# Transformer layer on one core: attention scores computed in 32-row strips of TensorE, the strips built through DRAM, the layer norms on GpSimd

### Which function is being tuned?

```python
q = (ln(x) @ Wq + bq).reshape(B, S, 16, 8).transpose(0, 2, 1, 3)   # k, v alike
q, k = apply_rope(q, rope), apply_rope(k, rope)
scores = jnp.einsum('bhqd,bhkd->bhqk', q, k) / math.sqrt(8)
out = jnp.einsum('bhqk,bhkd->bhqd', softmax(scores), v)
x = x + out.transpose(0, 2, 1, 3).reshape(B, S, 128) @ Wo + bo

xf = ln(x)
gates = sigmoid(xf @ Wg); vals, idx = top_k(gates, 2); vals = vals / vals.sum(-1)
shared = silu(xf @ Ws1) * (xf @ Ws3) @ Ws2
routed = sum over the two experts of vals * (silu(xf @ We1) * (xf @ We3) @ We2)
x = x + (shared + routed) / 3
```

### Which lines change?

Each group of four heads is laid out in QT with one head per strip of 32 partitions: 24 rows (three products of 8 channels) of queries and keys, and two more rows for the maxima. A unit or head is now two matmuls of 256 columns over 24 or 26 rows of one strip; the unit of a pair lies two strips from its head. The strips are made by six stores to DRAM and four loads back, and the two maxima rows come in eight small transfers where there were four. Masked keys (KZ) and the token copies are gone. Both norms are applied on GpSimd instead of ScalarE, with their small steps; the values are evacuated on ScalarE without their bias, which goes into the output's bias. The pipeline begins one iteration earlier, all iterations are unrolled, the zero-fill of the scatter buffers moves from iterations 9 to 11 to iterations 1 to 3, and buffers that shared memory in the expert stage now have their own. The number of expert tiles and the iteration of the first routing stay.

```diff
+LEAD = 3
+NQ = 4
+NV = 5
+NROW = 3 * DH
+KA = NROW
...
-            return (0 <= i + 2 < NB, 0 <= i + 1 < NB, 0 <= i < NB, 0 <= i - 1 < NB, 0 <= i - 2 < NB)
...
+            return (0 <= i + LEAD < NB, 0 <= i + 1 < NB, 0 <= i < NB, 0 <= i - 1 < NB, 0 <= i - 2 < NB)
+
+        def run(iteration):
+            for i in range(-LEAD, NB + 2):
+                iteration(i)
...
+            def maxima_in(i):
+                sp.wait_ge(mts_ok, i + 1)
+                for g in range(G):
+                    for l in range(2):
+                        at = NROW + l
+                        sp.dma_start(QT[at:at + 32 * (J - 1) + 1:32, i % NQ, 0, g, :].bitcast(F32),
+                                     MT[8 * g + 4 * l:8 * g + 4 * l + 4, :].bitcast(F32)).then_inc(sh_ok[g], 16)
+            def rows_out(f):
+                def store(v, side, r):
+                    dst = qk_rows[f % 2][side].rearrange("j w g t -> j (w g) t")[:, G * DH * r:G * DH * (r + 1), :]
+                    sp.dma_start(dst, HL[:, f % 2, v, :].bitcast(F32)).then_inc(row_st[f % 2], 16)
+                if f >= 2:
+                    for j in range(J):
+                        sp.wait_ge(qk_ld[f % 2][j], 16 * (f // 2))
+                sp.wait_ge(hi_ok, f + 1)
+                store(0, 0, 0)
+                store(0, 0, 2)
+                store(2, 1, 0)
+                store(2, 1, 1)
+                sp.wait_ge(lo_ok, f + 1)
+                store(1, 0, 1)
+                store(3, 1, 2)
+            def strips_in(f):
+                sp.wait_ge(row_st[f % 2], 16 * 6 * (f // 2 + 1))
+                if f < NQ:
+                    sp.wait_ge(setup_dve, 2 + f)
+                else:
+                    sp.wait_ge(sb_ok, (f - NQ + 1) * H)
+                for j in range(J):
+                    src = qk_rows[f % 2][:, j].rearrange("a w g t -> w a (g t)")
+                    dst = QT[32 * j:32 * j + NROW, f % NQ, :, :, :].rearrange("p a g t -> p a (g t)").bitcast(F32)
+                    sp.dma_start(dst, src).then_inc(qk_ld[f % 2][j], 16)
...
-                        sp.dma_start(QK[KA:KB, ph, 0, g, :].bitcast(F32), MT[8 * g:8 * g + 8, :].bitcast(F32)).then_inc(sh_ok[g], 16)
...
-                    def stack(g, r):
-                        q, k = ((0, 2), (1, 2), (0, 3))[r]
-                        sp.dma_start(QK[32 * r:32 * r + 32, pf, :, g, :].bitcast(F32),
-                                     flat[32 * g:32 * g + 32, q:k + 1:k - q, :].bitcast(F32)).then_inc(qk_ok[g], 16)
...
+                if i in ZERO_AT:
...
+            def apply(b, dst, r, n, done):
+
+                for a in range(TT):
+                    last = pool.tensor_scalar(dst[:, a, :], X[:, b * TT + a, :], r[:, a:a + 1], n[:, a:a + 1],
+                                              ALU.mult, ALU.subtract)
+                last.then_inc(done, 1)
...
+                pool.tensor_tensor(n[:, :], m[:, :, 0:1].rearrange("p a o -> p (a o)"), r[:, :], op=ALU.mult).then_inc(done, 1)
...
-            def pad_keys(f, pf, g):
-                pool.wait_ge(qk_ok[g], 16 * STACKS * (f + 1))
-                pool.tensor_tensor(KZ[:, pf, g, 0, :], QK[:, pf, 1, g, :].bitcast(F32),
-                                   mask(0).broadcast_to([P, S]), op=ALU.mult)
-                for j in range(1, J):
-                    last = pool.tensor_scalar(KZ[:, pf, g, j, :], QK[:, pf, 1, g, :].bitcast(F32),
-                                              mask(j), 1.0, ALU.mult, ALU.mult)
-                last.then_inc(kz_ok, 1)
-            def keep_tokens(t):
-                pool.wait_ge(xf_ok, t + 1)
-                pool.tensor_copy(XF[:, bass.ds(t * S, S)], xf)
-                pool.tensor_copy(XN2[:, tiles(t), :], xn2).then_inc(keep_ok, 1)
...
+                def values_evac():
+                    if f == 0:
+                        act.wait_ge(setup_pool, 3)
+                    act.wait_ge(v_ok, f + 1)
+                    if f >= NV:
+                        act.wait_ge(pv_ok, (f - NV + 1) * G)
+                    act.activation(VX[:, f % NV, :, :, 0:DH],
+                                   ps[:, PM, 0:S].rearrange("p (a h d) -> p a h d", a=TT, h=H),
...
-                dve.tensor_scalar(v[:, :], m[:, :, 1:2].rearrange("p a o -> p (a o)"), EPS, None, ALU.add)
-                dve.tensor_scalar(n[:, :], m[:, :, 0:1].rearrange("p a o -> p (a o)"), -1.0, None,
-                                  ALU.mult).then_inc(done, 1)
...
-                    dve.tensor_tensor(VX[:, pf, :, :, 0:DH],
-                                      ps[:, PM, 0:S].rearrange("p (a h d) -> p a h d", a=TT, h=H),
-                                      brow[:, 0:1, :].rearrange("p o (h d) -> p o h d", h=H)
...
-                    hp, qt = u // 2, u % 2
-                    dve.tensor_reduce(MX[:, qt, 2 * hp:2 * hp + 2],
-                                      ps[:, SA + u % 2, :].rearrange("p (h k) -> p h k", h=2),
+                    dve.tensor_reduce(MX[:, :, h], ps[:, SA + u % 2, :].rearrange("p (q k) -> p q k", q=TT),
                                       op=ALU.max, axis=AX.X).then_inc(mx_ok, 1)
...
-                def unit(u):
+            def iteration(i):
+                front, maxima, scores, tail, gates = stages(i)
+                f, a, t, gt = i + LEAD, i + 1, i - 1, i - 2
+                def unit(s):
                     if not maxima:
                         return
-                    a = i + 1
-                    if u % G == 0:
-                        pe.wait_ge(kz_ok, a * G + u // G + 1)
-                    n = a * H + u
-                    if dyn or n >= 2:
-                        pe.wait_ge(mx_ok, n - 1)
-                    hp, qt = u // 2, u % 2
-                    g, j = hp // 2, 2 * (hp % 2)
-                    mm(ps[:, SA + u % 2, :], QK[0:KA, pa, 0, g, qt * P:(qt + 1) * P],
-                       KZ[0:KA, pa, g, j:j + 2, :], start=True, stop=True).then_inc(sa_ok, 1)
-                def head(slot):
-                    if not (tail if slot < J else scores):
+                    h = G * (s // G) + (s + 2) % G
+                    g, j = h // G, h % G
+                    if s < G:
+                        pe.wait_ge(qk_ld[a % 2][j], 16 * (a // 2 + 1))
+                    if a * H + s >= 2:
+                        pe.wait_ge(mx_ok, a * H + s - 1)
+                    lo = 32 * j
+                    for k in range(TT):
+                        last = mm(ps[:, SA + s % 2, k * S:(k + 1) * S],
+                                  QT[lo:lo + KA, a % NQ, 0, g, k * P:(k + 1) * P],
+                                  QT[lo:lo + KA, a % NQ, 1, g, :], start=True, stop=True)
+                    last.then_inc(sa_ok, 1)
+                def head(s):
+                    if not (tail if s < J else scores):
                         return
-                    b, h = (t, H - J + slot) if slot < J else (i, slot - J)
-                    pb = (ph - 1) % NBUF if slot < J else ph
-                    n = b * H + h
-                    if h % J == 0:
-                        pe.wait_ge(sh_ok[h // J], (b + 1) * 16)
-                    if dyn or n >= 3:
+                    b, h = (t, H - J + s) if s < J else (i, s - J)
+                    n, g, j = b * H + h, h // J, h % J
+                    if j == 0:
+                        pe.wait_ge(sh_ok[g], 32 * (b + 1))
+                    if n >= 3:
                         pe.wait_ge(ex_ok, n - 2)
-                    g, j = h // J, h % J
-                    for kt in range(TT):
-                        last = mm(ps[:, SB + (pb + h) % 3, kt * S:(kt + 1) * S],
-                                  KZ[0:KB, pb, g, j, kt * P:(kt + 1) * P], QK[0:KB, pb, 0, g, :],
-                                  start=True, stop=True)
+                    lo = 32 * j
+                    for k in range(TT):
+                        last = mm(ps[:, SB + n % 3, k * S:(k + 1) * S],
+                                  QT[lo:lo + KB, b % NQ, 1, g, k * P:(k + 1) * P],
+                                  QT[lo:lo + KB, b % NQ, 0, g, :], start=True, stop=True)
                     last.then_inc(sb_ok, 1)
+                def pair(s):
+                    unit(s)
+                    head(s)
...
-                unit(0); head(0)
+                if i == -LEAD:
+                    output_bias()
+                pair(0); maxima_rows()
                 if scores:
                     front_tokens()
-                unit(1); head(1); maxima_rows(); heads(2)
-                unit(2); head(2); unit(3)
+                pair(1); heads(2)
+                pair(2); pair(3)
                 if scores:
                     queries()
-                head(3); unit(4)
+                pair(4)
                 if scores:
                     keys()
-                head(4)
+                pair(5)
                 if scores:
                     values()
-                unit(5); head(5)
-                unit(6); head(6)
-                unit(7); heads(3); head(7)
-                unit(8); head(8)
```

(246 more changed lines are left out.)

610 lines of the change are left out of this document (266 added, 344 removed).

### Where does the old version spend its time?

How to read it: one execution, slowest core, us unless ns; L and a number is a source line. 1 busy time by engine, 2 the same in 40 slices (tenths; PEclk the granted TensorE clock), 3 DMA queues, 4 the chain that set the end, 5 groups by cost and what they waited for, 6 DMA issues and landing times. The chain is left out here.

```text
span 578.3 us, 11457 instructions
## 1 busy us (share of the span) xinstructions
PE 490.3 (85%) x3270; PEld 339.4 (59%) x3270; DVE 383.5 (66%) x988; ACT 287.5 (50%) x701; POOL 342.1 (59%) x535
## 2 busy tenths in 40 slices
PE   3689999999999998997995976757999999997920
PEld 2346777666767775775764643434666666664620
DVE  5588999989899997885997724415444444672451
ACT  2017676777667775774773663112545454542200
POOL 5766668786678766774680176716770077602773
PEclk9659999999999998998997996958999999998975
DMA  4612211332223326735220011112442245413232
GB/s 143 158 26 56 58 36 36 77 84 58 53 61 83 82 45 166 193 79 146 45 57 1 4 47 34 52 56 80 136 129 83 79 123 132 127 55 94 71 90 64
DMA packets 61858, 46.24 MB, mean 80 GB/s; under 512 B 7408, under 2 KB 57840, under 8 KB 61808
## 3 DMA queue, kind: packets, MB, share of 16 engines
q1 hardware_dynamic: 57712, 37.22, 25.3%
q0 software_dynamic: 4096, 8.40, 5.2%
HBM read 15.97 MB, written 16.52 MB: 56 GB/s over the span
## 5 line engine op out<-in xcount | busy, mean ns | idle before, releaser
L762 DVE TENSOR_REDUCE MX<-ps 128x2 f32<-128x512 f32 x256 | 168.4, 684 | 31.9 <-PE ps L1026 29.2
L516 ACT ACTIVATE PR<-ps 128x512 f32<-128x512 f32 x256 | 146.4, 596 | 80.1 <-PE ps L1043 78.8
L1026 PE MATMUL ps<-KZ,QK 96*128 96x512 f32 x256 | 121.0, 479 | 15.0 <-DVE MX L762 10.2
L1043 PE MATMUL ps<-QK,KZ 104*128 104x256 f32 x512 | 115.4, 310 | 8.5 <-DMA QK<-MT 7.0
L1043 PEld LDWEIGHTS ps<-QK,KZ 104*128 104x128 f32 x512 | 91.6, 194 | 41.2 <-issue 17.3
L385 POOL DMA_INDIRECT PR<-ys,SLOT x64 | 60.7, 949 | 76.2 <-issue 45.7
L416 POOL TENSOR_SCALAR KZ<-QK,cst 128x256 fp32r<-128x256 f32 x192 | 89.2, 483 | 0.0
L1278 PE MATMUL ps<-up_raw,tok 128*128 x156 | 81.8, 607 | 0.0
L368 POOL DMA_INDIRECT xs<-XN,SLOT x64 | 61.8, 966 | 33.4 <-issue 18.8
L945 DVE COPY tok<-ps 128x256 f32<-128x256 f32 x78 | 33.0, 423 | 65.3 <-PE ps L1289 62.6
L996 PE MATMUL ps<-PR,VX 128*32 128x256 f32 x1024 | 70.4, 393 | 1.3 <-ACT PR L516 0.9
(11 more groups left out here) (115 smaller groups left out, 725.7 us busy)
## 6 DMA issues: line engine op xcount, KB each, us to landing
QK<-HL SPq DMA_DIRECT2D x192, 64.0 KB, 2.1
xs<-zero SPq DMA_DIRECT2D x6, 832.0 KB, 6.5
HL<-xs SPq DMA_DIRECT2D x26, 192.0 KB, 2.6
ys<-late SPq DMA_DIRECT2D x26, 192.0 KB
up_raw<-in_w_up SPq DMA_DIRECT2D x9, 256.0 KB, 2.7
out<-X SPq DMA_DIRECT2D x8, 256.0 KB, 2.4
dn_raw<-in_w_down SPq DMA_DIRECT2D x9, 128.0 KB, 2.5
QK<-MT SPq DMA_DIRECT2D x64, 8.0 KB
```

Source lines behind the costliest of these rows:

```text
L516: act.activation(PR[:, h % 8, :, :], ps[:, SB + (pb + h) % 3, :].rearrange("p (a t) -> p a t", a=TT), ACT.Exp, scale=SCALE).then_inc(ex_ok, 1)
L762: dve.tensor_reduce(MX[:, qt, 2 * hp:2 * hp + 2], ps[:, SA + u % 2, :].rearrange("p (h k) -> p h k", h=2), op=ALU.max, axis=AX.X).then_inc ...
L1026: mm(ps[:, SA + u % 2, :], QK[0:KA, pa, 0, g, qt * P:(qt + 1) * P], KZ[0:KA, pa, g, j:j + 2, :], start=True, stop=True).then_inc(sa_ok, 1)
L1043: last = mm(ps[:, SB + (pb + h) % 3, kt * S:(kt + 1) * S], KZ[0:KB, pb, g, j, kt * P:(kt + 1) * P], QK[0:KB, pb, 0, g, :], start=True, sto ...
```

### How fast was the old version?

| | us |
|---|---|
| time, median of 3 runs (range) | 580.98 (580.52 to 581.06) |
| the profiled execution, its own time | 580.12 |
| its span in the profile | 578.3 |
| PE busy in the span | 490.3 (85%) |
| DVE busy | 383.5 (66%) |
| ACT busy | 287.5 (50%) |
| POOL busy | 342.1 (59%) |

### Did it help?

The edit cost 14.6% of the run time.

| | us |
|---|---|
| before, median of 4 runs (range) | 580.99 (580.52 to 581.06) |
| changed, median of 4 runs (range) | 670.88 (661.78 to 682.0) |
| ratio, 95% interval | 1.146 (1.135 to 1.157) |
| the profiled execution of the changed kernel | 682.0, span 680.0 |

The changed kernel is 90 us slower by the medians. The ratio is that of the fast runs alone, the two of 661.78 and 669.45 us against those before. The kernel no longer repeats itself: its four runs spread over 20 us, with a mean granted clock of 0.755 to 0.789.

A forecast was written before the change was run, and what follows sets the result against it. TensorE was taken to set the attention stage's pace, with VectorE close behind. From 581 us, 28 us for some 14 sequences and 2 us more come off, giving 551 us, between 532 and 577.

The forecast's parts named there:

- the full clock of the old trace: Attention stage: between 100 and 200 us TensorE sets the pace, busy 96.60 us at full clock, VectorE 90.40 us.
- The cost of a sequence at full clock: Attention stage: a sequence falls from 19.05 to 17.0 us, 2.0 us less; some 14 sequences count, 28 us.
- one saving: Attention pairs on TensorE: overlapping row strips take at least 0.13 us off 0.90 us per pair, 2.1 us a sequence.
- their weight loads as the limit: Attention pairs: with streams halved, four weight loads of 192 ns instead of three limit a pair, about 0.77 us.
- VectorE's work: Attention stage: 17.2 us per sequence, less 0.42 us for values and about 0.9 us of norm steps, leaves 15.9 us.
- Waits for the maxima: Attention stage: eight small transfers for the maxima may cost up to 0.3 us a sequence.
- The start: Pipeline filling: relieving GpSimd of masks, busy 18.62 of 20 us, about pays for one more iteration and the DRAM trip.
- The strongest way to the slower side: Attention: strips do not overlap, pairs stay 0.90 us, 0.3 us a sequence and 4 us filling added: 589 us; slower 0.10.

### Why was the prediction wrong?

The prediction was 551 us, 30 us faster, with 532 to 577 as its range; the kernel took 670.9 us, 90 us slower.

**Main cause: the granted TensorE clock.** The changed kernel's scores contract over 24 and 26 rows in place of 96 and 104, and on so few rows TensorE stays at half clock for long, although it is busy almost without a pause. The kernel before, with nothing altered but its contraction cut to 32 rows, went from 581 to 830.5 us; TensorE was busy 100.00 us of 100 at a clock of 0.50, where it had 1.00. In the changed kernel 13 of 14 sequences have a mean clock of 0.50 to 0.94, and the 14 took 342.0 us in place of 262.7. Behind a wait of 2.48 us it ran 62 us at 0.50, busy 60.39 of them; the kernel before had its full clock back within 8 us of a wait of 4.1. An estimate from these numbers: 14 sequences of 17.05 us, their length at full clock, would be 239 us; of the 103 us above that some 30 are waits for the maxima and most of the other 73 are low clock. The forecast took the full clock of the old trace over to a new kind of matmul. That is the step that failed.

**The cost of a sequence at full clock came out by luck.** The forecast was 17.0 us in place of 19.05, from one saving: a unit and a head together would cost TensorE 0.77 us in place of 0.90, with their weight loads as the limit. With the zero-fill moved back, and in another run with heads that do not wait for the maxima, there are undisturbed sequences of the new layout at full clock, both of 17.05 us; at half clock such a sequence took 28.26 us.

But two errors cancel in it. From start to start a pair went from 0.66 to 0.43 us, which is 10.5 to 7.0 us a sequence where 2.1 us less was forecast, since the weight loads of different strips overlap as well and are no limit. All other matmuls went from 8.0 to 10.1 us a sequence, which the forecast had at nothing: four projection matmuls on 128 rows take 1.06 us in place of 0.68 before the next matmul on strips starts. That changing between strips and the full array costs this is read from the timelines and was not tried. VectorE's work was 14.7 us and not 15.9. All 14 sequences at 17.05 us would be less than the 262.7 us of before.

The page "TensorE: Matmul & The Clock Gate" of the Trainium skill says in its part on packing small matmuls that matmuls in different tiles of the array, row groups among them, run at the same time. This trace agrees: four strips started within 0.02 us.

**Waits for the maxima: up to 0.3 us a sequence was forecast, 30.1 us in ten waits came, where the kernel before had 7.0 in four.** Eight small transfers take 4.4 us to issue where four took 2.8; the shorter pairs reach the wait sooner, which is argued. With the wait and the maxima rows left out, the kernel took 606.8 us, 64 less: about half of it is the waits, and the rest is probably half clock that they had brought on. In that kernel too a sequence of 28.26 us ran at 0.50, with TensorE busy 97% of it and no such wait. So waits start the low clock, few rows keep it. Moving the zero-fill from iterations 1 to 3 back to 9 to 11 gave 674.9 us, no change.

**The start: no loss was forecast (2 us less for all that is not a sequence), 14.3 us more came.** GpSimd's masks are gone, but the pipeline's extra iteration brings VectorE earlier to the statistics of sequence 3. These wait for the last and largest load of the input, and the rotation of the next keys stands behind them. The timeline of VectorE in the changed kernel:

```profile
33.32 0.49 DVE L617 BATCH_NORM_STATS2 stat<-X 128x6 f32<-128x128 f32 x2 [11.66 <-DMA X<-in_x]
```

Sequence 3 lies in the load before that one, so the wait is not even needed. That the 14.3 us are mostly these 11.66 is read from the trace and was not tried.

**The strongest way to the slower side was the wrong one.** It was that strips would not overlap, at 589 us. They overlapped. The clock was no rival at all, though the old trace had shown that TensorE can be busy at half clock: 14.71 of 20 us at 0.50 at the start.

**What decides is not only how busy TensorE is.** Between 100 and 200 us it was busy 100.00 us on 32 rows and had a clock of 0.50; on 96 and 104 rows it was busy 96.60 us and had 1.00. The Trainium skill's page "TensorE: Matmul & The Clock Gate", in its part on the clock gate, ties the clock to how busy TensorE has been; the measurement goes further and decides. Adding matmuls on all 128 rows to the changed kernel brought the clock back, from 0.69 to 1.00 between 200 and 300 us with 8 or 16 a sequence, though they also took most of the waits away. At 0.33 us each, 8 cost what they gave (670.0 us) and 16 cost more (710.1 us).

Open: how many rows are enough (only 32, and 96 with 104, were compared), and what the layout would take if the clock were held for nothing. Whether rows of zeros count was not tried either: in the kernel before, three of four key rows are masked to zero, so that 24 of its 96 rows give products, as in the changed kernel, and 8 when cut to 32 rows.

### What carries over to other kernels?

Before small contractions are packed into strips, ask what clock the chip will grant them: the pairs can get cheaper (0.66 to 0.43 us here) while the clock falls by half. Count what they cost from start to start, with the matmuls between them. A cheap test is the old kernel with its contraction cut short and nothing else altered. Where a pair's time shrinks, also look again at each transfer that had just been in time, and in a pipeline that starts earlier at which load each first step waits for.

### What did the runs show of the hardware?

- Half clock is a state that keeps itself up. The kernel before leaves it by 62 us at the latest, holds 1.00 until 224 us and is back from its falls at 224 and 266 us within 8 us each; cut to 32 rows it had 0.50 in every stretch from 100 to 600 us, with TensorE busy in all of the time from 100 to 500 us. The changed kernel lies between: the same instructions took 17.05 us a sequence at 1.00 and 28.26 us at 0.50, and either state lasted for several sequences.
- Times scatter with it: 580.5 to 581.1 us before, 661.8 to 682.0 after, 596.0 to 644.8 with no wait for the maxima, where the mean clocks of the shortest and the longest run are 0.85 and 0.76.
- Weight loads of strips overlap each other: one takes 182 ns at full clock (median of 42), and eight of them with their matmuls fitted into 0.45 us.
- Matmuls on 128 rows between strip matmuls take longer from start to start than between matmuls on 96 and 104 rows: 1.06 us against 0.68 for four of 256 columns.
